# Node tiles and the small pack loaded from ScalarE's queue, column tiles from SyncE's first instruction on

## The chip, the cores and the metric

The kernel runs on all 8 cores of one Trainium2 chip. Each core computes one graph of the batch, and no data pass between cores. The metric is the device time in microseconds of the slowest core.

## What is computed

For each of 8 graphs with 1024 nodes of width 128 and a weighted, mostly empty adjacency matrix, four graph layers run one after the other. Each is preceded by a layer normalisation with a ReLU, and its result is added to x:

```
h = relu(layernorm(x)); x = x + mlp((1 + eps) * h + adj @ h)
h = relu(layernorm(x)); x = x + relu((D^-1/2 (adj + I) D^-1/2 @ h) @ W.T + b)
h = relu(layernorm(x)); x = x + attention of 8 heads, scores + adj * w_head, masked where adj == 0
h = relu(layernorm(x)); x = x + graph attention of 4 heads (softmax of adj mixed with masked logits), elu, mean
```

This case concerns the start: the loads, the first normalisation, and the first product adj @ h.

## The kernel before

Everything lives in on-chip memory, one graph to a core. The 1024 nodes are 8 tiles of 128 (T = 8). The program is written out per engine, and engines meet at semaphores.

All input loads are issued by SyncE, in one queue, in the order of the code. First comes `xin[:, 0:4, :]`, the first four node tiles, 256 KB (line 360). Then come column tile 0 of the adjacency matrix, `adjT[:, 0, :]`, 512 KB (line 362), the other four node tiles (line 364) and the small pack `small` of 70.5 KB with b2, eps and other short vectors (line 365). Column tiles 1 to 7 follow (line 362), then the `early` weights, the eight row tiles `adjN` of 512 KB each (line 368), and the later weights.

VectorE waits for `x_loaded[0]` and takes the statistics of node tiles 0 to 1 and 2 to 3 (lines 1039 to 1045). GpSimd raises the variance to the power -1/2 (line 416), VectorE makes the coefficients (line 1052), and ScalarE writes the normalised tiles hN (line 486). Node tiles 4 to 7 wait for `x_loaded[1]`. VectorE then waits for `small_loaded`, makes 1 + eps and `identE` (lines 1084 and 1085), and normalises tiles 6 and 7 itself (lines 1057 and 1059).

TensorE first multiplies an identity matrix 11 times as a warm-up (line 749). Then `aggregate(0, ...)` goes over the node tiles m: it waits for column tile m and for hN of tile m and adds two multiplications of 512 columns (line 726); from m = 2 on it adds the own term of tile m - 2 with `identE` (line 719). In the trace each of these multiplications in float32 is two records. The MLP follows (lines 757 and 766), and VectorE adds its result to x at line 1132. VectorE then works on through the second normalisation, the sum of row tile 7 (line 1102) and the row maxima (line 1106).

Of the kernel before, what the change touches and what calls it, by code (L numbers as in the profile page):

```python
# [24 lines left out]
def graph_layers(nc, x_in, adj_rows, adj_cols, small_in, early_in, late_in, turned_in, out, scratch, shifts, rho_row, sizes):  # L25

    _, T, D = x_in.shape
    N = T * P
    C1, H, H3 = sizes["hidden"] // P, sizes["heads"], sizes["gat_heads"]
# [7 lines left out]
    HT = T // 2  # L37
# [87 lines left out]
    with ExitStack() as ctx:  # L125
        def sb(name, shape, dt=F32):
            return ctx.enter_context(nc.sbuf_tensor(name, shape, dt))

        def sem(name):
            return ctx.enter_context(nc.semaphore(name))  # L130
# [13 lines left out]
        small = sb("small_sb", [P, small_in.shape[1]])  # L144
# [52 lines left out]
        xin = sb("xin", [P, T, P])  # L197
# [28 lines left out]
        small_loaded = sem("small_loaded")  # L226
        early_loaded, late_loaded, turned_loaded, x_loaded = sem("early_loaded"), sem("late_loaded"), sem("turned_loaded"), [sem(f"x_loaded{k}") for k in range(2)]
# [82 lines left out]
        def wait_read(eng, *key):  # L310

            u, n = uses[key]
            eng.wait_ge(free[u], n + 2)
# [23 lines left out]
        def freed(ins, *key):  # L337
            return ins.then_inc(free[uses[key][0]], 1)
# [18 lines left out]

        @block.sync
        def _(sp):
            sp.dma_start(xin[:, 0:HT, :], x_in[:, 0:HT, :]).then_inc(x_loaded[0], 16)  # L360
            for t in range(T):
                sp.dma_start(adjT[:, t, :], adj_cols[t]).then_inc(cols_in[t], 16)
                if t == 0:
                    sp.dma_start(xin[:, HT:T, :], x_in[:, HT:T, :]).then_inc(x_loaded[1], 16)
                    sp.dma_start(small[:, :], small_in).then_inc(small_loaded, 16)
            sp.dma_start(early[:, :], early_in).then_inc(early_loaded, 16)
            for t in range(T):
                sp.dma_start(adjN[:, t, :], adj_rows[t]).then_inc(rows_in[t], 16)
            sp.dma_start(late[:, :], late_in).then_inc(late_loaded, 16)
            sp.dma_start(ring[:, 2, 0:turned_in.shape[1]], turned_in).then_inc(turned_loaded, 16)  # L370


            for s in range(2):
                sp.wait_ge((k_part, q_part)[s == 0], PARTS)
                sp.dma_start(scratch[s].rearrange("k r n -> r k n"), parts[:, s, :, :]).then_inc(parts_out, 16)
            sp.wait_ge(parts_out, 32)
            for s, dst in ((0, qs), (1, ks)):
                src = scratch[s].rearrange("k (h d) n -> k d h n", h=H)
                order = (0, 0, 0, 1, 1, 2) if s == 0 else (0, 1, 2, 0, 1, 0)
                for i, k in enumerate(order):  # L380
                    sp.dma_start(dst[i * HD:(i + 1) * HD, :, :], src[k]).then_inc(stacked, 16)
            for c in range(2):
                wait_read(sp, "maxT", c)
                sp.dma_start(shifts[c * 4 * N:(c + 1) * 4 * N].rearrange("(k p) -> k p", p=P), mrow[:, c, :]).then_inc(shift_out, 16)
                sp.wait_ge(shift_out, 16 * c + 16)
                sp.dma_start(qs[KS:KS + 1, 4 * c:4 * c + 4, :].rearrange("a h n -> a (h n)"),
                             shifts[c * 4 * N:(c + 1) * 4 * N].unsqueeze(0)).then_inc(shift_in[c], 16)

            wait_read(sp, "rho")
            sp.dma_start(rho_row.rearrange("(k p) -> k p", p=P), rho_rows).then_inc(rho_out, 16)  # L390
            sp.wait_ge(rho_out, 16)
            for h in range(H3):
                if h == 1:
                    sp.wait_ge(rho_in[0], 16)
                sp.dma_start(rho[h], rho_row[h * N:(h + 1) * N].unsqueeze(0).to_broadcast([P, N])).then_inc(rho_in[h], 16)
            for k, part in enumerate(ACC_PARTS):
                c = slice(part[0], part[-1] + 1)
                sp.wait_ge(out_ready, k + 1)
                sp.dma_start(out[:, c, :], elu_total.rearrange("p (t d) -> p t d", t=T)[:, c, :]).then_inc(x_stored, 16)
            sp.wait_ge(x_stored, len(ACC_PARTS) * 16)  # L400
# [81 lines left out]
        def _(act):  # L482
            def normalise(k, g, src):
                act.wait_ge(ln_coef, group_number(k, g))
                for t in range(LN_GROUPS[k][g][0], min(LN_GROUPS[k][g][1], LN_ACT)):
                    nc.scalar.activation(hN[:, t, :], src[:, t, :], ACT.Relu, bias=nm[:, t:t + 1],  # L486
                                         scale=rstd[:, t:t + 1]).then_inc(h_ready, 1)
# [42 lines left out]
            def shift_row(c):  # L530
                u = wait_full(act, "maxT", c)
                freed(nc.scalar.activation(mrow[:, c, :], u[0:4 * T, 0:P], ACT.Copy), "maxT", c)

            for g in range(3):
                normalise(0, g, xin)
            act.wait_ge(setup_pool, 5)
# [926 lines left out]
```

## Time and profile before

| | |
|---|---|
| median of 3 runs | 321.55 us (321.51 to 321.68) |
| the profiled execution's own time | 320.97 us |
| its span on the slowest core | 319.1 us (cores 316.3 to 319.1) |
| TensorE busy in the span | 282.6 us, 89% |
| VectorE busy in the span | 259.0 us, 81% |
| ScalarE busy in the span | 224.9 us, 70% |
| GpSimd busy in the span | 125.2 us, 39% |
| moved by DMA | 18.09 MB, mean 57 GB/s |

The span is the time from the first to the last instruction of one core in the profiled execution; that execution's time is a little longer. Times in the rows count from the start of the core's span. All cores run the same program, so a core that differs from another differs in waits or in its clock.

### The profile page before, as it was taken

What the parts mean: (1) busy time and instruction counts of PE and PEld (TensorE: products, weight loads), DVE (VectorE), ACT (ScalarE), POOL (GpSimd) and SP (SyncE); (2) the same over time, 40 slices, a digit from 0 to 9 for tenths busy, and PEclk for the clock granted to TensorE, in tenths of its full rate; (3) what the DMA queues carried; (4) which work ended last, traced back from release to release, by engine and by line L of the source; (5) the groups of instructions that cost most, each with busy time, mean ns of one, the idle gap of its engine ahead of it and who ended that gap; (6) DMA issues with size and microseconds to landing.
All of it is one profiled execution on the core that took longest, in us unless ns stands there. A gap on an engine that the chain in (4) does not pass through costs nothing.

```text
span 319.1 us, 4350 instructions; the slowest of 8 cores (316.3 to 319.1 us)
## 1 busy us (share of the span) xinstructions
PE 282.6 (89%) x1589; PEld 157.7 (49%) x1594; DVE 259.0 (81%) x426; ACT 224.9 (70%) x272; POOL 125.2 (39%) x67
## 2 busy tenths in 40 slices
PE   6899999868989899887878778778999999999992
PEld 5346558523434345511111111127544588999992
DVE  1725899678999999999999999967253888999985
ACT  1665678657878786688888888866849656979712
POOL 1591599200000000799887879991760000000000
PEclk9799999999999999999999999999999999999998
DMA  6999500006996000000000000000004500000001
GB/s 163 318 316 333 181 0 3 0 1 202 156 146 89 0 4 0 3 2 0 0 0 4 0 0 3 0 0 2 0 2 94 170 0 2 1 2 0 2 0 66
DMA packets 6872, 18.09 MB, mean 57 GB/s; under 512 B 802, under 2 KB 1346, under 8 KB 6850
## 3 DMA queue, kind: packets, MB, share of 16 engines
q1 hardware_dynamic: 6852, 17.83, 21.7%
q8 instruction: 12, 0.20, 0.3%
q14 instruction: 8, 0.07, 0.1%
HBM read 15.70 MB, written 2.13 MB: 56 GB/s over the span
## 4 chain that ended last, share of the span: by engine, by line
PE 55%; DVE 33%; issue 7%; DMA 2%; ACT 1%; POOL 1%; DVEq 0%; POOLq 0%
PE U L993 18%; PE U L874 9%; PE U L703 8%; DVE ring L1282 7%; DVE ring L1219 7%; DVE U L1227 5%; PE U L726 5%; PE U L942 4%; DVE stat L1106 3%; PE U L948 2%; DMA xin<-x_tiles 2%; PE U L989 2%; DVE st L1039 1%; POOL stat L416 1%; ACT hN L486 1%
## 5 line engine op out<-in xcount | busy, mean ns | idle before, releaser
L1282 DVE SCALAR_TENSOR_TENSOR ring<-pm,col,U 128x1024 f32<-128x1024 f32 x64 | 77.7, 1277 | 3.6 <-PE U L703 3.6
L602 ACT ACTIVATE ring<-ring 128x1024 f32<-128x1024 f32 x64 | 67.7, 1058 | 14.1 <-DVE ring L1282 7.9
L993 PEld LDWEIGHTS U<-stacks,ring 128*128 128x128 f32 x512 | 57.6, 192 | 2.2 <-DVE stacks L1311 1.2
L993 PE MATMUL U<-stacks,ring 128*128 128x129 f32 x512 | 57.8, 275 | 0.4 <-DVE stacks L1311 0.4
L435 POOL TENSOR_SCALAR m<-adjT 128x1024 f32<-128x1024 f32 x8 | 29.1, 3633 | 70.3 <-DVE mneg L1237 69.1
L491 ACT ACTIVATE ring<-U 128x1024 bf16<-128x1024 f32 x48 | 45.4, 1030 | 8.8 <-DVE mx L1217 5.6
L703 PE MATMUL U<-stacks 97*128 97x512 bf16 x128 | 37.5, 384 | 14.8 <-DVE ring L1282 14.0
L858 PE MATMUL U<-adjN,misc 128*128 128x512 bf16 x125 | 35.2, 379 | 5.9 <-DVE mx L1227 2.6
L874 PE MATMUL U<-ring,va 128*32 128x512 f32 x256 | 33.9, 604 | 1.5 <-ACT ring L602 1.5
L726 PE MATMUL U<-adjT,hN 128*128 128x512 f32 x64 | 31.3, 624 | 2.7 <-ACT hN L486 2.6
L703 PEld LDWEIGHTS U<-stacks 97*128 97x128 bf16 x128 | 7.3, 97 | 53.1 <-DVE ring L1282 51.1
L1219 DVE TENSOR_TENSOR ring<-ring 128x1536 bf16<-128x1536 bf16 (+2 forms) x40 | 29.6, 755 | 1.4 <-ACT ring L491 0.8
L863 PE MATMUL U<-adjN,identB 128*128 128x512 bf16 x94 | 28.1, 379 | 0.1
L858 PEld LDWEIGHTS U<-adjN,misc 128*128 128x128 bf16 x128 | 11.5, 97 | 23.4 <-DVE mx L1227 6.1
L440 POOL TENSOR_TENSOR pm<-m,adjT 128x1024 f32<-128x1024 f32 x8 | 19.0, 2377 | 6.9 <-DVEq L1272 6.5
L1380 DVE SCALAR_TENSOR_TENSOR ring<-stacks,td,adjT 128x1024 f32<-128x1024 f32 x16 | 19.9, 1278 | 2.2 <-ACT stacks L654 2.2
L749 PE MATMUL U<-ident 128*128 128x128 f32 x132 | 18.8, 300 | 1.6 <-POOL ident L409 1.6
L416 POOL TENSOR_TENSOR stat<-stat,col 128x4 f32<-128x4 f32 (+1 forms) x10 | 9.3, 932 | 27.3 <-DVE stat L1045 27.3
L749 PEld LDWEIGHTS U<-ident 128*128 128x128 f32 x132 | 18.1, 215 | 2.2 <-POOL ident L409 1.6
L468 POOL TENSOR_TENSOR adjT<-adjT,caT 128x1024 f32<-128x1024 f32 x8 | 19.1, 2443 | 0.1
L441 POOL TENSOR_TENSOR pm<-m,adjT 128x1024 f32<-128x1024 f32 x8 | 19.0, 2378 | 0.0
L726 PEld LDWEIGHTS U<-adjT,hN 128*128 128x128 f32 x64 | 11.8, 200 | 13.8 <-issue 13.8
(177 smaller groups left out, 412.6 us busy)
## 6 DMA issues: line engine op xcount, KB each, us to landing
adjT<-adj_cols SPq DMA_DIRECT2D x8, 512.0 KB, 10.9
adjN<-adj_rows SPq DMA_DIRECT2D x8, 512.0 KB, 17.9
stacks<-scratch_qk_parts SPq DMA_DIRECT2D x12, 256.0 KB, 12.1
scratch_qk_parts<-misc SPq DMA_DIRECT2D x2, 768.0 KB, 4.8
misc<-scratch_rho SPq DMA_DIRECT2D x3, 512.0 KB, 6.4
late_sb<-late SPq DMA_DIRECT2D x1, 900.0 KB, 20.2
xin<-x_tiles SPq DMA_DIRECT2D x2, 256.0 KB, 6.2
tmpT<-scratch_rho SPq DMA_DIRECT2D x1, 512.0 KB, 8.1
```

What stands on the lines that cost most here:

```text
L435: nc.gpsimd.tensor_scalar(m0[:, :], adjT[:, j, :], 0.0, MASKED, ALU.is_equal, ALU.mult).then_inc(m0_ready, 1)
L491: freed(nc.scalar.activation(dst, u[:, :], ACT.Copy), *key)
L602: nc.scalar.activation(ring[:, n % RING, :], ring[:, n % RING, :], ACT.Exp).then_inc(weights, 1)
L703: last = pe.matmul(half(u, i), lhsT, half(rhs, i), start=True, stop=True)
L726: last = pe.matmul(half(u, k), hN[:, m, :], half(adjT[:, m, :], k), start=(m == 0), stop=(m == T - 1 and k == 0), skip_group_check=True)
L749: pe.matmul(U[3][:, 0:P], ident[:, :], ident[:, :], start=True, stop=True)
L858: last = pe.matmul(half(u, i), parts[:, 0, 0, t * P:(t + 1) * P], half(kh[h], i), start=True, stop=t < DIRECT)
L863: last = pe.matmul(half(u, i), identB[:, :], half(maskN[t], i), start=False, stop=True)
L874: last = pe.matmul(pv[32 * h4:32 * h4 + 32, k * HALF:(k + 1) * HALF], va[:, j, HG * g + h4, :], half(ring[:, (b * HG + h4) % RING, :], k), ...
L993: return pe.matmul(acc_of(h, t), ring[:, j, t * P:(t + 1) * P], vals[:, j, h, :], start=(j == 0 and t in (0, 3, 6)), stop=(j == T - 1), sk ...
L1219: ins = V.tensor_tensor(f[:, :, 0:width], f[:, :, 0:width], f[:, :, width:2 * width], ALU.max)
L1282: ins = V.scalar_tensor_tensor(ring[:, n % RING, :], pm[:, bass.ds(sign[h] + (j % 2) * 2 * N, N)], wabs[:, h:h + 1], u[:, :], ALU.mult, AL ...
```

## The change

ScalarE issues the two halves of the node tiles and the small pack, as its first instructions, ahead of its first wait. SyncE no longer issues them, so that it starts with column tile 0 and issues the eight column tiles in a row. Semaphores, destinations and all work on the other engines stay as they were. Lines from 361 on move up by up to four.

```diff
@@ SyncE
         def _(sp):
-            sp.dma_start(xin[:, 0:HT, :], x_in[:, 0:HT, :]).then_inc(x_loaded[0], 16)
             for t in range(T):
                 sp.dma_start(adjT[:, t, :], adj_cols[t]).then_inc(cols_in[t], 16)
-                if t == 0:
-                    sp.dma_start(xin[:, HT:T, :], x_in[:, HT:T, :]).then_inc(x_loaded[1], 16)
-                    sp.dma_start(small[:, :], small_in).then_inc(small_loaded, 16)
             sp.dma_start(early[:, :], early_in).then_inc(early_loaded, 16)
@@ ScalarE
+            act.dma_start(xin[:, 0:HT, :], x_in[:, 0:HT, :]).then_inc(x_loaded[0], 16)
+            act.dma_start(xin[:, HT:T, :], x_in[:, HT:T, :]).then_inc(x_loaded[1], 16)
+            act.dma_start(small[:, :], small_in).then_inc(small_loaded, 16)
             for g in range(3):
                 normalise(0, g, xin)
```

SyncE's queue before, from its first instruction on (`xin` is the node tiles, `adjT` the column tiles, `adjN` the row tiles):

```order
L358 UNCONDITIONAL_BRANCH
L360 DMA xin<-x_tiles 128x512
L362 DMA adjT<-adj_cols 128x1024
L364 DMA xin<-x_tiles 128x512
L365 DMA small_sb<-small 128x141
L362 DMA adjT<-adj_cols 128x1024 x7
L366 DMA early_sb<-early 128x514
L368 DMA adjN<-adj_rows 128x1024 x8
```

The same place in the changed kernel:

```order
L358 UNCONDITIONAL_BRANCH
L361 DMA adjT<-adj_cols 128x1024 x8
L362 DMA early_sb<-early 128x514
L364 DMA adjN<-adj_rows 128x1024 x8
L365 DMA late_sb<-late 128x1800
```

Three transfers have left this queue, and column tiles 0 to 7 stand together at its head.

ScalarE's first instructions in the changed kernel, of which before only those without DMA were there:

```order
L477 UNCONDITIONAL_BRANCH
L530 DMA xin<-x_tiles 128x512
L531 DMA xin<-x_tiles 128x512
L532 DMA small_sb<-small 128x141
L482 ACT_TABLE_LOAD
L482 ACTIVATE hN<-xin,stat 128x128 x6
L536 ACTIVATE stacks<-col 1x8192
L538 ACTIVATE va<-col 128x64x16
```

The three issues stand ahead of the table load, which before was ScalarE's first instruction.

## Rows read from the trace of the kernel before

**Rows 1.** Spans of five of the cores, and their mean granted TensorE clock

```profile
core 0: 319.1 us, clock 0.992
core 1: 318.3 us, clock 0.997
core 3: 318.9 us, clock 0.991
core 6: 318.4 us, clock 0.992
core 7: 316.8 us, clock 0.999
```

**Rows 2.** Timeline of core 0: start us, us, engine, line, what, [idle before]

```profile
0.72 1.28 ACT L486 ACT_TABLE_LOAD   x1 [0.72 <-PEq L1453]
0.73 0.38 SPq L360 DMA_DIRECT2D xin<-x_tiles  x1
1.17 0.42 SPq L362 DMA_DIRECT2D adjT<-adj_cols  x1
1.62 5.06 PE L749 MATMUL U<-ident 128*128 128x128 f32 x22 [1.62 <-POOL ident L409]
6.47 0.49 DVE L1039 BATCH_NORM_STATS2 st<-xin 128x6 f32<-128x128 f32 x2 [6.47 <-DMA xin<-x_tiles]
...
8.65 1.78 ACT L486 ACTIVATE hN<-xin,stat 128x128 f32<-128x128 f32 x4 [6.64 <-DVE stat L1052]
9.28 7.08 PE L726 MATMUL U<-adjT,hN 128*128 128x512 f32 x12 [2.60 <-ACT hN L486]
...
11.13 0.29 DVE L1085 TENSOR_SCALAR identE<-ident,col 128x128 f32<-128x128 f32 x1
12.98 0.29 DVE L1059 TENSOR_SCALAR hN<-hN 128x256 f32<-128x256 f32 x1
...
16.20 0.38 PE L719 MATMUL U<-identE,hN 128*128 128x128 f32 x2
```

**Rows 3.** Core 0 in stretches: engines' busy us, granted clock, DMA share, GB/s

```profile
0.00:6.00 6.00, 4.38 (x20) 4.38 (x21) 0.00 (x0) 1.28 (x1) 0.79 (x9) 1.00 0.52 100
6.00:7.00 1.00, 0.68 (x4) 0.39 (x2) 0.49 (x2) 0.00 (x0) 0.00 (x0) 1.00 1.05 358
7.00:8.00 1.00, 0.00 (x0) 0.00 (x0) 0.81 (x5) 0.00 (x0) 0.29 (x1) 1.00 1.01 353
10.30:13.50 3.20, 3.20 (x5) 1.26 (x4) 2.16 (x13) 1.26 (x4) 1.10 (x2) 0.50 1.01 296
```

**Rows 4.** Timeline of core 7

```profile
3.87 0.49 DVE L1039 BATCH_NORM_STATS2 st<-xin 128x6 f32<-128x128 f32 x2 [3.87 <-DMA xin<-x_tiles]
9.86 3.70 PE L726 MATMUL U<-adjT,hN 128*128 128x512 f32 x8 [1.02 <-DMA adjT<-adj_cols]
...
34.88 1.22 DVE L1102 TENSOR_REDUCE stat<-adjN 128x1 f32<-128x1024 f32 x1 [0.40 <-DMA adjN<-adj_rows]
36.61 1.22 DVE L1106 TENSOR_REDUCE stat<-adjN 128x1 f32<-128x1024 f32 x1
```

**Rows 5.** Core 7 in stretches, columns as in Rows 3

```profile
0.00:3.10 3.10, 1.48 (x7) 1.48 (x8) 0.00 (x0) 1.28 (x1) 0.79 (x9) 1.00 0.25 84
0.00:5.00 5.00, 3.38 (x16) 3.38 (x17) 0.95 (x6) 1.28 (x1) 0.79 (x9) 1.00 0.50 116
5.00:6.00 1.00, 1.00 (x8) 0.91 (x7) 0.82 (x6) 0.00 (x0) 0.71 (x1) 1.00 0.86 287
```

**Rows 6.** Timeline of VectorE on core 0

```profile
30.59 0.42 DVE L1132 TENSOR_TENSOR x<-xin,U 128x256 f32<-128x256 f32 x1 [2.96 <-PE U L766]
...
38.91 1.22 DVE L1106 TENSOR_REDUCE stat<-adjN 128x1 f32<-128x1024 f32 x1
```

**Rows 7.** Timeline of VectorE on core 1

```profile
36.25 1.22 DVE L1102 TENSOR_REDUCE stat<-adjN 128x1 f32<-128x1024 f32 x1 [1.48 <-DMA adjN<-adj_rows]
```

**Rows 8.** Core 3 in one stretch, columns as in Rows 3

```profile
71.00:74.40 3.40, 3.40 (x10) 1.20 (x9) 1.93 (x4) 1.24 (x2) 0.00 (x0) 0.50 1.02 376
```

## Prediction

> **What bounds the kernel now.** I began with the list of cores [rows 1], because the time is that of the slowest one. They differ by 2.7 us: core 7 ends at 316.8 with a mean granted clock of 0.999, core 0 at 319.1 with 0.992. So something that only some cores suffer sets the time, and it shows in the clock of TensorE.
>
> The timeline of core 0 from its start shows where [rows 2]. The first half of the node tiles, xin[0:4] (I call it x0), is issued at 0.73 us and VectorE starts on it at 6.47. ScalarE normalises the first tile at 8.65, and TensorE, whose 11 warm-up multiplications ended at 6.68 (1.62 plus 5.06), starts the aggregation at 9.28, after 2.60 us of idling. Of that aggregation the stretch from 10.3 to 13.5 ran at a granted clock of 0.50 [rows 3], so at 1.2 GHz in place of 2.4. VectorE then waits for TensorE at 30.59 and from there works without a gap to the row maxima at 38.91 [rows 6]. Nothing between 6.47 and 30.59 waits for a transfer on this path, so on core 0 each us of x0's landing is a us of the end.
>
> Core 7 is the other kind [rows 4]. There x0 is used at 3.87, the clock stays whole, and TensorE waits 1.02 us for a column tile, until 9.86. It ends 2.3 us ahead of core 0, and what holds it is the column tiles first and row tile 7 later (0.40 us of waiting before 34.88). On core 1 that last wait is 1.48 us, until 36.25 [rows 7], and the core ends at 318.3 [rows 1]. Core 3 reads 318.9 although it too is an early one: it had a stretch at 0.50 much later, from 71.0 to 74.4 [rows 8].
>
> So the slowest core is one on which x0 lands late. Core 6, with 318.4 and 0.992, is the fastest of that kind [rows 1].
>
> **The change, part by part.** It moves three transfers from SyncE's queue to ScalarE's. Nothing is computed otherwise and no byte is added.
>
> *Three issues on ScalarE.* An issue takes 0.38 to 0.42 us on SyncE [rows 2]; three take 1.2. ScalarE's table load of 1.28 us, now at 0.72, then ends near 3.3. The first activation is at 8.65 on core 0, and its data are there at 3.87 at the earliest, with statistics still between [rows 2, 4]. Cost 0. If that cover were gone it would be 1.2 us.
>
> *SyncE's queue, three issues shorter.* Column tile 0 is issued at 0.73 in place of 1.17, and what follows the small pack by three issues, 1.2 us, sooner. Core 0's aggregation waits for no column tile [rows 2], so nothing comes of it there; core 7 can gain from its 1.02 us, but does not set the time. From 6 us on the engines move 350 to 360 GB/s [rows 3], so the order of issue no longer decides, only bytes do: row tile 7 has the same bytes ahead of it and lands at most 0.44 us sooner.
>
> *x0 beside column tile 0.* This is the term. Before, x0 (256 KB, 262 thousand bytes) had the engines to itself ahead of the first column tile. Now it shares them. If the two queues are served in turn, x0 is done when it and an equal number of rows of the column tiles have moved: both have 128 rows, so all of column tile 0 (524 thousand bytes), together 786. Core 0 moved 600 in its first 6.00 us (100 GB/s) and then 358 GB/s [rows 3], so 786 is reached at 6.52. Today x0 is used at 6.47 [rows 2], when about as much has moved: in the slow first microseconds column tile 0 already runs beside the last pieces of x0. That is why I expect little. Downward: the stream may start 0.44 earlier, so 6.1, or 0.35 gained. Upward: on core 7 x0's own 262 thousand had moved by 3.10 (84 GB/s [rows 5]), and VectorE started at 3.87 [rows 4]; with such 0.8 between bytes and start core 0 would start at 7.3, 0.85 lost. I take 0.25, the middle.
>
> *The early cores.* On core 7, 786 is reached at 5.72 (580 in 5.00 us, then 287 GB/s [rows 5]) instead of x0's use at 3.87, a loss of 1.9 or more. TensorE would then start near 8.7 to 9.3, like core 0, idle as long, and may get the half clock too. Those cores become like the slow ones; they don't set a new time, but the slowest is now picked from eight instead of four. Of a spread of 0.7 (318.4 to 319.1 [rows 1]) I give that 0.05.
>
> *x1 and the small pack.* By bytes they come later too: 2.1 million instead of 1.1 before the small pack is in, near 10.2 by the 600 at 6.00 and 353 GB/s after. VectorE takes the pack just before 11.13, and what it makes of it is first used by TensorE at 16.20; tiles 6 and 7 are normalised by 13.27 (12.98 plus 0.29) and used after 16.20 [rows 2]. Cover about 3 us or more. Cost 0. With x0 as late as before, the first to suffer beyond it would be the aggregation's fifth node tile.
>
> A rule of the Trainium skill bears on this, DMA: Bandwidth & Descriptors, section Issuing engines are not separate DMA queues: transfers issued from different engines run on the same 16 DMA engines and interleave, and one saves only the issuing time. By it the change would be worth 0 on core 0, where no issue is waited for; the sum by shared bytes gives 0.25. No run of the kernel before has two queues, so the trace can't decide between them.
>
> **Sum.** 0.25 plus 0.05 is 0.3 us. The profiled execution took 320.97 with a span of 319.1; the median of the runs is 321.55, 0.58 above it. I add to both: span 319.4, profiled time 321.3, **median 321.85**, or 321.9. A difference under 0.2%, 0.64 us, is about what this kernel's measurement can't tell from none.
>
> **Rivals.**
> *Column tiles go first (slower).* If SyncE's ring gets more than its turn, x0 is in only when column tiles 0 and 1 are, 1,311 thousand bytes: 600, then 358 and 353 GB/s, at 8.0 on core 0 [rows 3]. That is 1.5 us on the path: 323.1. For it: column tile 0 is now issued first or at the same time and its rows are twice as long. Against it: ScalarE can issue x0 at the same moment as SyncE issues tile 0, and tile 1 only an issue later. It decides from 0.64 us on, so from x0 used at 7.1.
> The Trainium skill's page DMA: Bandwidth & Descriptors, section Queues, rings and completion order, has each engine alternate between queues by whole packets of about 9 to 17 descriptors. One tile puts 8 rows on each of 16 engines, so by that rule up to two column tiles could pass first, which is this rival; no row of before shows it.
>
> *x0 escapes the slow microseconds (faster).* If a ring of its own gets x0 through on all cores as on core 7, use at 3.87, the half-clock stretch goes and column tiles bound the start. Core 0 would gain up to 2.8 us at the aggregation. But row tile 7 then decides, as on core 1 with 318.3, or a late half-clock stretch, as on core 3 with 318.9 [rows 1, 7, 8]. The slowest core would be near 318.3: 0.8 us gained, 320.75; without these two, 316.8, 2.3 gained, 319.2. For it: ScalarE issues x0 as early as SyncE did. Against it: more bytes compete in just the microseconds in which 100 GB/s is all that moves. It decides from 0.64 us gained, x0 used before 5.8 on all cores.
>
> *The change doesn't act.* ScalarE would have to issue after its table load, 1.28 us later. The order of instructions has the three issues first, so I leave this out.
>
> **How the numbers follow.** Little change, by the shared bytes: 0.50, with its own range from -0.35 to +0.9, so 321.2 to 322.45. Column tiles first: 0.32. Escape: 0.18. Of the forecast's half, its upper end (over 0.64) is slower: some 0.06, and none of it is faster by so much. The slow rival keeps 0.02 and the fast one 0.01 for a result within the bound. So faster 0.17, same 0.47, slower 0.36. The range goes down to the row-tile bound of the faster case, 320.7, and up to the slow rival's 323.1 and a little, 323.2; outside are the full gain below and two late tiles plus a longer half clock above, together under 0.2.
>
> **What would show it.** Core 0's kind of core: VectorE's first statistics at 6.1 to 7.3, the aggregation 2.8 us behind. Cores of core 7's kind should be gone: first statistics past 5.7 everywhere, TensorE idle over 2 us and a clock near 0.992 on nearly all. VectorE at most briefly idle for x1 and for the small pack, no wait of the aggregation for node tiles 4 to 7, and column-tile waits gone. I am wrong if x0 is used before 5 us on the slowest core, or after 7.5, or if the slowest core is set by row tile 7.

## The result, and the profile after

The changed kernel takes 323.67 us (median of 5 runs, 323.29 to 323.74) against 321.55 before: a ratio of 1.0065, with a 95% interval of 1.0051 to 1.0079. The prediction was 321.9 with a range of 320.7 to 323.2, so it missed above. The profiled execution took 323.62 us with a span of 321.8; that of before, 320.97, lay 0.58 under its own median, so the two spans differ by 2.7 where the medians differ by 2.12. In some executions of any of these kernels the cores of one die show a lower granted clock and the time is some per cent longer; every time, median and ratio here leaves these out.

The list of cores of the changed kernel, us and mean granted clock of TensorE:

```profile
core 0: 319.2 us, clock 0.991
core 1: 320.5 us, clock 0.996
core 2: 319.2 us, clock 0.991
core 3: 321.4 us, clock 0.987
core 4: 319.5 us, clock 0.990
core 5: 321.8 us, clock 0.987
core 6: 319.9 us, clock 0.997
core 7: 321.7 us, clock 0.987
```

The fast core of before (316.8 in [rows 1]) is gone, and three cores show 0.987, which none of the five cores of [rows 1] had.

The start of core 5, the slowest, in time order, to be laid beside [rows 2]:

```profile
0.72 0.41 ACTq L530 DMA_DIRECT2D xin<-x_tiles  x1
0.73 4.87 SPq L361 DMA_DIRECT2D adjT<-adj_cols  x8
1.62 5.05 PE L748 MATMUL U<-ident 128*128 128x128 f32 x22 [1.62 <-POOL ident L405]
...
8.06 0.49 DVE L1038 BATCH_NORM_STATS2 st<-xin 128x6 f32<-128x128 f32 x2 [8.06 <-DMA xin<-x_tiles]
10.87 8.31 PE L725 MATMUL U<-adjT,hN 128*128 128x512 f32 x12 [4.21 <-ACT hN L482]
12.53 0.15 DVE L1083 TENSOR_SCALAR col<-small_sb 128x1 f32<-128x1 f32 x1
14.57 0.29 DVE L1058 TENSOR_SCALAR hN<-hN 128x256 f32<-128x256 f32 x1
19.02 0.39 PE L718 MATMUL U<-identE,hN 128*128 128x128 f32 x2
```

x0 was issued no later than before, 0.72 against 0.73, but VectorE starts on it at 8.06 in place of 6.47: 1.59 us. The first three node tiles of the aggregation then take 8.15 us (10.87 to 19.02) in place of 6.92 (9.28 to 16.20): 1.23 more. Together 2.82.

The same core in stretches (us, busy time of the engines, granted clock, DMA share, GB/s), as [rows 3]:

```profile
0.00:6.00 6.00, 4.38 (x20) 4.38 (x21) 0.00 (x0) 1.28 (x1) 0.79 (x9) 1.00 0.61 108
6.00:7.00 1.00, 0.67 (x4) 0.39 (x2) 0.00 (x0) 0.00 (x0) 0.00 (x0) 1.00 0.89 248
7.00:8.00 1.00, 0.00 (x0) 0.00 (x0) 0.00 (x0) 0.00 (x0) 0.00 (x0) 1.00 1.02 360
9.90:13.30 3.40, 2.43 (x3) 1.17 (x4) 2.12 (x15) 1.76 (x4) 1.42 (x3) 0.51 0.96 318
13.30:16.70 3.40, 3.40 (x5) 1.33 (x4) 2.83 (x7) 2.75 (x3) 2.10 (x2) 0.50 0.99 307
```

The bandwidth did not fall over the first 6 us: 108 GB/s against 100. From 6 to 7 it was lower, 248 against 358, so that by 8.00 the core had moved 1,256 thousand bytes against 1,311 in [rows 3], which is 0.15 us at 360 GB/s. What changed is above all whose bytes they were, and the half clock (1.2 GHz in place of 2.4) now holds from 9.9 to 16.7, twice as long as before.

VectorE on core 5, where the MLP's result is added:

```profile
33.40 0.42 DVE L1131 TENSOR_TENSOR x<-xin,U 128x256 f32<-128x256 f32 x1 [4.13 <-PE U L765]
```

It is 2.81 us behind the same step in [rows 6], and the spans differ by 2.7. Between these two cores all of the difference therefore arises before 19 us and is carried to the end.

When VectorE first works on x0, in us from the core's start, in one profiled execution of each kernel:

| kernel | core 0 | 1 | 2 | 3 | 4 | 5 | 6 | 7 |
|---|---|---|---|---|---|---|---|---|
| before | 6.47 | 3.94 | 5.98 | 3.98 | 4.09 | 6.04 | 5.79 | 3.87 |
| changed | 6.59 | 7.80 | 6.85 | 7.85 | 6.88 | 8.06 | 6.63 | 8.29 |
| column tiles only after x0 | 3.80 | 3.74 | 3.82 | 3.78 | 3.90 | 3.87 | 3.85 | 3.79 |
| one queue, column tile 0 first | 7.51 | 7.09 | 7.54 | 6.28 | 6.86 | 7.27 | 7.36 | 6.74 |
| x1 and small pack on ScalarE | 4.62 | 6.69 | 4.60 | 6.55 | 4.36 | 5.77 | 4.14 | 6.18 |
| queues exchanged | 7.84 | 6.56 | 7.37 | 6.33 | 7.24 | 7.84 | 7.96 | 6.35 |
| x1 and small pack ahead of column tile 0 | 4.17 | 3.88 | 3.74 | 4.18 | 3.92 | 3.95 | 4.15 | 3.94 |

### The profile page after: what moved, and what is told of

It is laid out like the page before. It is cut to its first block, busy times and chain, and to the rows that moved or that the text cites. A ratio compares the mean times of both kernels' runs of the same rounds, so it can differ in the third digit from the quotient of the medians.

```text
span 321.8 us, 4355 instructions; the slowest of 8 cores (319.2 to 321.8 us)
## 1 busy us (share of the span) xinstructions
PE 284.3 (88%) x1594; PEld 158.1 (49%) x1594; DVE 258.9 (80%) x426; ACT 225.2 (70%) x272; POOL 125.1 (39%) x67
## 4 chain that ended last, share of the span: by engine, by line
PE 55%; DVE 33%; issue 6%; DMA 2%; ACT 1%; POOL 1%; DVEq 0%; POOLq 0%
PE U L992 17%; PE U L873 9%; PE U L702 8%; DVE ring L1281 7%; DVE ring L1218 7%; DVE U L1226 5%; PE U L725 5%; PE U L941 4%; DVE stat L1105 3%; PE U L947 2%; DMA xin<-x_tiles 2%; PE U L988 2%; DVE st L1038 1%; POOL stat L412 1%; ACT hN L482 1%
## 5 line engine op out<-in xcount | busy, mean ns | idle before, releaser
L725 PE MATMUL U<-adjT,hN 128*128 128x512 f32 x64 | 32.5, 644 | 4.3 <-ACT hN L482 4.2
```

The lines of the kernel that those rows point to most:

```text
L725: last = pe.matmul(half(u, k), hN[:, m, :], half(adjT[:, m, :], k), start=(m == 0), stop=(m == T - 1 and k == 0), skip_group_check=True)
```

## The experiments

Two theories stood for the late x0. S, sharing: the column tiles' rows take turns with x0's on the same 16 engines. Q, queue: ScalarE's queue as such starts later or moves more slowly. A third, K, says that the late x0 costs twice, because TensorE, idle for longer, starts its aggregation at the half clock. Whether that makes the changed kernel lose more than the kernel before, which has half-clock stretches too, is taken up after the runs. Ratios are to the kernel before, run on the same chip in the same rounds.

**Column tiles only after x0.**

```diff
         def _(sp):
+            sp.wait_ge(x_loaded[0], 16)
             for t in range(T):
```

> The changed kernel, but SyncE waits for the first half of the node tiles (x0) before it issues the first column tile, so x0 has no column tile beside it. Theory S (sharing: x0 is late because the 16 engines serve column-tile rows in turn with its own): VectorE's first statistics come at 3.8 to 4.5 us on all cores, as on core 7 before, in place of 6.6 to 8.3. Theory Q (ScalarE's queue itself starts late or slowly): 5.5 us or later, with the column tiles away. Both: column tiles are issued some 3 us later, so the stream of row tiles ends about 3 us later too, row tile 7 near 38 to 39, and VectorE waits for it; the total is no measure of x0 here and comes out near 321 to 324 by either.

Measured: 322.73 us (321.97 to 324.32), ratio 1.0058 (1.0037 to 1.0078). VectorE on core 6 and the first issue of a column tile there:

```profile
3.85 0.49 DVE L1039 BATCH_NORM_STATS2 st<-xin 128x6 f32<-128x128 f32 x2 [3.85 <-DMA xin<-x_tiles]
```

```profile
3.84 4.47 SPq L362 DMA_DIRECT2D adjT<-adj_cols  x8
```

x0 is there at 3.74 to 3.90 us on all eight cores, through ScalarE's queue. That queue isn't slow; Q falls, and S stands. The run also shows that the two kinds of core of before are not two kinds of x0 load: with nothing beside it, x0 takes the same time on each. The total is no gain, since TensorE now waits for column tile 0 until 7.8 to 9.5.

**One queue, column tile 0 first.**

```diff
-            sp.dma_start(xin[:, 0:HT, :], x_in[:, 0:HT, :]).then_inc(x_loaded[0], 16)
             for t in range(T):
                 sp.dma_start(adjT[:, t, :], adj_cols[t]).then_inc(cols_in[t], 16)
                 if t == 0:
+                    sp.dma_start(xin[:, 0:HT, :], x_in[:, 0:HT, :]).then_inc(x_loaded[0], 16)
```

> The kernel before with one edit: SyncE issues column tile 0 ahead of x0, all in its one queue. Theory S: x0 has the same 786 thousand bytes to wait for as in the changed kernel, first statistics at 6.5 to 8, time within 0.3% of the changed kernel, 322.7 to 324. Theory Q: without ScalarE's queue the loss of the changed kernel is gone but for 0.45 us of issue, time 321.5 to 322.3.

Measured: 322.95 us (322.69 to 323.33), ratio 1.0048 (1.0021 to 1.0075). Without any second queue most of the loss is there: 0.48% of the changed kernel's 0.65%, with intervals that overlap. Two queues act on x0 much as a column tile placed ahead of it does.

**Only x1 and the small pack on ScalarE.**

```diff
             for t in range(T):
                 sp.dma_start(adjT[:, t, :], adj_cols[t]).then_inc(cols_in[t], 16)
-                if t == 0:
-                    sp.dma_start(xin[:, HT:T, :], x_in[:, HT:T, :]).then_inc(x_loaded[1], 16)
-                    sp.dma_start(small[:, :], small_in).then_inc(small_loaded, 16)
 ...
+            act.dma_start(xin[:, HT:T, :], x_in[:, HT:T, :]).then_inc(x_loaded[1], 16)
+            act.dma_start(small[:, :], small_in).then_inc(small_loaded, 16)
```

> The kernel before with only the second half of the node tiles (x1) and the small pack moved to ScalarE; x0 stays first in SyncE's queue, ahead of column tile 0. Theory S: x0 now has x1's rows beside it instead of nothing ahead of column tile 0, 524 thousand bytes to its landing instead of 262 but half of what the changed kernel has; first statistics between the two kernels, 5 to 7.3 us on the slowest kind of core, time 321.8 to 323. Theory Q: x0 is on SyncE's queue, so it lands as before, 3.8 and 6.5 us, and the time is 321.0 to 321.8.

Measured: 321.75 us, ratio 1.0015 (1.0001 to 1.0030). x0 comes at 4.14 to 6.69, some 0.3 us later than before on either kind of core. The loss is small. The time lies just below what S expected (321.8 to 323) and just inside what Q did (321.0 to 321.8), so this run doesn't separate them.

**The queues exchanged.** x0, x1 and the small pack stay on SyncE, and ScalarE issues the column tiles.

```diff
         def _(sp):
             sp.dma_start(xin[:, 0:HT, :], x_in[:, 0:HT, :]).then_inc(x_loaded[0], 16)
-            for t in range(T):
-                sp.dma_start(adjT[:, t, :], adj_cols[t]).then_inc(cols_in[t], 16)
-                if t == 0:
-                    sp.dma_start(xin[:, HT:T, :], x_in[:, HT:T, :]).then_inc(x_loaded[1], 16)
-                    sp.dma_start(small[:, :], small_in).then_inc(small_loaded, 16)
+            sp.dma_start(xin[:, HT:T, :], x_in[:, HT:T, :]).then_inc(x_loaded[1], 16)
+            sp.dma_start(small[:, :], small_in).then_inc(small_loaded, 16)
 ...
+            for t in range(T):
+                act.dma_start(adjT[:, t, :], adj_cols[t]).then_inc(cols_in[t], 16)
             for g in range(3):
                 normalise(0, g, xin)
```

> The two queues exchanged: x0, x1 and the small pack alone on SyncE, the column tiles issued by ScalarE as its first instructions, at the same moment. Theory S: the two streams still share the engines, so x0 is late as in the changed kernel, first statistics 6.3 to 8.3 us, time 322.7 to 324. Theory Q: x0 is on the faster queue and lands as before or sooner, 3.8 to 6.5, column tiles late; time 320.5 to 322. ScalarE's eight issues take some 5 us, its table load ends near 7, which costs under 0.5 us by either.

Measured: 325.68 us (three executions, 325.29 to 326.74), ratio 1.0132 (1.0099 to 1.0165). x0 is at 6.33 to 7.96, as late as on ScalarE's queue. It doesn't matter which of the two queues carries x0; it matters that column tiles run beside it. The time is 1.7 us above the upper end of what S expected. On core 2 of this run the aggregation waited for late column tiles:

```profile
24.88 1.98 PE L725 MATMUL U<-adjT,hN 128*128 128x512 f32 x4 [0.37 <-DMA adjT<-adj_cols]
28.31 1.98 PE L725 MATMUL U<-adjT,hN 128*128 128x512 f32 x4 [1.22 <-DMA adjT<-adj_cols]
```

All eight cores have such waits after 20 us, and no core has them of the changed kernel or the kernel before. The row tiles are now in the other queue and can run beside the last column tiles; that they delay them is argued, no run isolates it.

**The changed kernel with 20 warm-up multiplications.**

```diff
-    WARM = (11, 2, 14, 14, 4, 9, 3)
+    WARM = (20, 2, 14, 14, 4, 9, 3)
```

> The changed kernel with 20 warm-up multiplications instead of 11, which at 0.46 us each last until about 10.8 us and fill TensorE's idle time before the aggregation. It asks how much of the loss is the clock. Theory K (the late x0 costs twice, once as a later start and again because TensorE, idle for 2.8 to 4.7 us, runs its first multiplications at the half clock): no stretch at 0.50 at the start on any core, the first three node tiles take 5.2 us instead of 6.9 to 8.3, and the time falls by 2 to 3 us to 320.7 to 321.7. If only the later start costs: time within 0.6 us of the changed kernel's 323.67.

Measured: 322.48 us (320.78 to 323.11), ratio 1.0036 (1.0018 to 1.0055). TensorE on core 0 of this run, and two stretches there:

```profile
1.62 6.37 PE L748 MATMUL U<-ident 128*128 128x128 f32 x40 [1.62 <-POOL ident L405]
10.30 5.39 PE L725 MATMUL U<-adjT,hN 128*128 128x512 f32 x12 [2.31 <-ACT hN L482]
15.53 0.38 PE L718 MATMUL U<-identE,hN 128*128 128x128 f32 x2
```

```profile
9.30:12.70 3.40, 2.40 (x6) 1.23 (x7) 2.19 (x15) 1.75 (x4) 1.41 (x3) 1.00 0.99 321
12.70:16.10 3.40, 3.40 (x10) 1.57 (x10) 2.83 (x8) 2.71 (x3) 2.10 (x2) 1.00 1.02 322
```

The three node tiles take 5.23 us (10.30 to 15.53) in place of 8.15 on the changed kernel's core 5, and 5.22 or 5.23 on all eight cores, so none has a half-clock stretch at the start. The extra multiplications lasted less than I had reckoned (6.37 us for 20, against 5.05 for 11), so 2.31 us of idling were left, and the clock held all the same. x0 is as late as without them, 6.28 to 7.92.

The time expected for K, 320.7 to 321.7, was missed: the profiled execution had 320.78, but it was the lowest of ten. In all ten the slowest core had a mean clock of 0.991 to 0.993. On core 2 of the profiled one that is a later stretch:

```profile
71.60:75.00 3.40, 3.40 (x10) 1.16 (x9) 2.14 (x6) 1.65 (x2) 0.00 (x0) 0.50 1.02 370
```

Such a stretch struck a core of before as well [rows 8]. In this profiled execution, with the start cured, the core that had one was the slowest, 319.0.

**The kernel before with 15 warm-up multiplications.**

```diff
-    WARM = (11, 2, 14, 14, 4, 9, 3)
+    WARM = (15, 2, 14, 14, 4, 9, 3)
```

> The kernel before with 15 warm-up multiplications instead of 11, until about 8.5 us. Theory K: the late cores of before (x0 used near 6.5, start near 9.3) lose their half-clock stretch, 1.7 us; cores with an early x0 wait for column tile 1 until 9.9 anyway and lose little. Then row tile 7 or a later half-clock stretch bounds the slowest core, near a span of 318.3: time 320.3 to 321.0, 0.5 to 1.2 us under before. Otherwise no change within 0.3 us.

Measured: 320.39 us (319.12 to 320.92), ratio 0.9973 (0.9956 to 0.9990), within what K expected. This is faster than both kernels. Core 1 of this run has an x0 as late as before, at 6.30, and yet:

```profile
1.62 6.19 PE L749 MATMUL U<-ident 128*128 128x128 f32 x30 [1.62 <-POOL ident L409]
9.12 5.39 PE L726 MATMUL U<-adjT,hN 128*128 128x512 f32 x12 [1.31 <-ACT hN L486]
14.34 0.38 PE L719 MATMUL U<-identE,hN 128*128 128x128 f32 x2
```

5.22 us in place of the 6.92 in [rows 2]. This core was still the slowest, 318.5, by a stretch at 0.50 from 129.9 to 133.3.

**x1 and the small pack ahead of column tile 0**, all in SyncE's queue.

```diff
             sp.dma_start(xin[:, 0:HT, :], x_in[:, 0:HT, :]).then_inc(x_loaded[0], 16)
+            sp.dma_start(xin[:, HT:T, :], x_in[:, HT:T, :]).then_inc(x_loaded[1], 16)
+            sp.dma_start(small[:, :], small_in).then_inc(small_loaded, 16)
             for t in range(T):
                 sp.dma_start(adjT[:, t, :], adj_cols[t]).then_inc(cols_in[t], 16)
-                if t == 0:
-                    sp.dma_start(xin[:, HT:T, :], x_in[:, HT:T, :]).then_inc(x_loaded[1], 16)
-                    sp.dma_start(small[:, :], small_in).then_inc(small_loaded, 16)
```

> The kernel before with x1 and the small pack issued ahead of column tile 0, all in SyncE's queue: x0 has 0.9 us more before the first column tile is issued. Theory S: x0 is hit less on the late kind of core, first statistics at 4 to 5.8 us in place of 6.5, and column tiles land some 1 us later, so that TensorE starts on column tile 0 near 8 to 9; time 320.5 to 321.8. If x0 is late on those cores for another reason than what follows it in the queue, it stays at 6 to 6.5 and the time at 321.5 to 322.3.

Measured: 321.64 us, ratio 1.0021 (1.0005 to 1.0037). x0 is there at 3.74 to 4.18 on all eight cores; 0.9 us more before the first column tile's issue takes the late kind of core away. So an early x0 alone doesn't make the kernel faster. TensorE now waits for column tile 0, 326 KB further back in the queue, and gets the half clock. The aggregation and one stretch of core 2, then the aggregation of core 1:

```profile
8.92 6.81 PE L725 MATMUL U<-adjT,hN 128*128 128x512 f32 x12 [3.00 <-DMA adjT<-adj_cols]
```

```profile
9.50:11.00 1.50, 1.50 (x3) 0.58 (x2) 1.38 (x6) 1.37 (x3) 0.33 (x1) 0.50 0.90 287
```

```profile
8.62 8.19 PE L725 MATMUL U<-adjT,hN 128*128 128x512 f32 x12 [1.94 <-DMA adjT<-adj_cols]
```

Core 1 is slower still, 8.03 us for the three node tiles, but its rows give a granted clock of 1.00 there; that it ran at the half clock is inferred from how long the multiplications took.

**Two of these orders with more warm-up, and the changed kernel again.** One chip, same rounds.

> The changed kernel once more, on one chip and in the same rounds as the next two, as the measure for them. It should give 323.3 to 323.8, 0.5 to 0.8% over before, with x0 used at 6.3 to 8.3 us on all cores and one or two half-clock stretches on most.

Measured: 323.92 us (323.39 to 324.19), ratio 1.0060 (1.0039 to 1.0080), x0 at 6.28 to 8.56, both a little past what was expected. The loss is the same again, in rounds of its own.

```diff
 x1 and the small pack ahead of column tile 0, as above, and
-    WARM = (11, 2, 14, 14, 4, 9, 3)
+    WARM = (16, 2, 14, 14, 4, 9, 3)
```

> The run with x1 and the small pack ahead of column tile 0, with 16 warm-up multiplications instead of 11, until about 9.0 us. There x0 was used at 3.7 to 4.2 us on all cores, and TensorE waited for column tile 0 until 8.2 to 9.1, so it still idled 1.5 to 3.0 us and five cores ran at the half clock at the start. Theory K: no half clock at the start, time 0.8 to 1.7 us under that run's 321.8: 320.1 to 321.0, near the kernel before with 15 warm-ups (320.4). If the start alone counts: 321.5 to 322.

Measured: 321.32 us, ratio 0.9977 (0.9962 to 0.9992). The time is above the 320.1 to 321.0 expected; the kernel before read 321.95 on this chip, against 321.13 on that of the earlier run, so the ratios are compared. Without the extra warm-up it was 1.0021, so the clock is worth about 0.44% here. It is not better than the kernel before with 15 warm-ups, whose ratio is 0.9973.

```diff
 x1 and the small pack on ScalarE, as above, and
-    WARM = (11, 2, 14, 14, 4, 9, 3)
+    WARM = (15, 2, 14, 14, 4, 9, 3)
```

> The run with x1 and the small pack on ScalarE's queue and x0 first on SyncE's, with 15 warm-up multiplications. Without them it was 0.15% over before, with x0 used at 4.1 to 6.7 us. Theory K: as for the kernel before with 15 warm-ups, the half-clock stretch of the late cores goes; 320.2 to 321.0. It would show whether the partial move is worth anything once the clock is out of the way: under 320.1 if so.

Measured: 321.26 us, ratio 0.9993 (0.9974 to 1.0013): no gain that can be told from none, and above what was expected. Moving even the less urgent two loads to a second queue brings nothing.

**How much of the loss is the clock's.** Over all executions of three runs, spans of cores in us. The last column counts cores whose mean granted clock is under 0.990; one half-clock stretch leaves a core near 0.992, two leave it near 0.987.

| kernel | mean of all cores | mean slowest core | before, same chip and rounds | cores under 0.990 |
|---|---|---|---|---|
| changed | 320.76 | 322.02 | 318.29 and 319.96 | 67% |
| changed, 20 warm-ups | 318.81 | 320.47 | 317.58 and 319.22 | 0% |
| before, 15 warm-ups | 317.06 | 318.43 | 317.58 and 319.22 | 0% |

The changed kernel costs 2.47 us on the mean core and 2.06 on the slowest. With its clock held at the start, 1.23 and 1.25 are left. But holding the clock helps the kernel before as well, by 0.52 and 0.79, so the fair comparison is between the last two lines, both with the clock held and from the same rounds: 1.75 on the mean core and 2.04 on the slowest. So some 0.7 us of the mean core's loss is a longer half clock (a difference taken across two chips). Of the slowest core's loss, which is the kernel's, next to nothing is: it is as large when neither kernel has a half clock at the start, so it is the late x0 itself. On the four later cores of the profiled executions it came at 6.07 on average before and at 8.00 in the changed kernel, 1.93 us later.

## Why the prediction was wrong

**What bounds the kernel** was read rightly: x0's landing goes one to one into the end, on the slowest kind of core. 2.82 us at 19 us became 2.81 at the MLP and 2.7 in the span.

**Three issues on ScalarE, cost 0**: held. They took 0.41 to 0.45 us each, the table load of 1.28 us followed at 2.12, and ScalarE still waited 6.83 us before its first activation on core 5.

**x0 beside column tile 0** is the step that failed, in size. I took 0.25 us with an upper bound of 0.85; on the slowest core it was 1.59, and x0 was used at 8.06, past the 7.5 that I had named as the sign of being wrong. The mechanism was right: with turns at the engines, x0 and column tile 0 finish together. On core 5, times from issue to landing, first of the column tiles and then of the node tiles:

```profile
DMA to landing us min/median/max: 7.1/11.8/15.2
```

```profile
DMA to landing us min/median/max: 7.3/8.2/9.1
```

Column tile 0 can't have landed before 7.8 (0.73 plus 7.1), and x0 landed at 8.0. On all eight cores the shortest time of x0 is 0.1 to 0.2 us above the shortest of the column tiles. But core 5 had moved 648 thousand bytes by 6.00, 896 by 7.00 and some 1,280 by 8.06, so not at 786 but at 1,280. The error was to let the sum of bytes decide. What probably happens is that x0 is there only when the last of the 16 engines has done its rows, while the others go on with other bytes. Before, the same gap stood in my own rows: x0's own 262 against 770 moved when core 0 used it [rows 2, 3]. I read the equality of 786 and 770 as a sign that nothing would change, when it was that gap, and with twice the work ahead of x0 on each engine it stays or grows. That the gap is due to a lagging engine, and grows with the work ahead of x0, is argued from these numbers; no run isolates one, and the cause of the gap stays open.

**The early cores** did become later, as forecast, but not all alike: four cores use x0 at 6.59 to 6.88 and four at 7.80 to 8.29, and the later four are the slowest (320.5 to 321.8). Which cores these are says nothing about early cores of before, as the kinds aren't tied to a core: of cores 0 and 1 the first was late in the kernel before (6.47 and 3.94), and the second in the same order of loads with 15 warm-ups (4.64 and 6.30).

**The clock** had no term in my sum. I wrote that the other cores may get the half clock too; that it might last longer I named only as something beyond the range. On core 5 it did: 4.21 us of idling and half clock from 9.9 to 16.7, where on core 0 before 2.60 of idling had gone with one of half the length. It is worth 1.23 us between these two cores. The length of the idling alone doesn't decide it: on core 6 of the same execution 2.76 us went with 7.64 for the three node tiles, and on core 2 of the run with column tiles only after x0, 2.54 went with 5.23, the time at the full clock. In the time of the kernel this term hardly shows, as the table above says: 2.06 us of loss with it, 2.04 without.

**Column tiles first**, the slow rival, gave 323.1 with 0.32, and by size it was nearest. Its mechanism isn't what happened: column tile 1 was issued at 1.1 at the earliest, so with 7.1 us at the least it landed after 8.2, when x0 was already in use. The Trainium skill's rule of packets of 9 to 17 descriptors per turn (DMA: Bandwidth & Descriptors, section Queues, rings and completion order) would let two tiles pass; core 5 shows x0 landing with the first. The Trainium skill's other rule there, that a second issuing engine saves issue time only (section Issuing engines are not separate DMA queues), agrees with the bandwidth, 108 against 100 GB/s in the first 6 us. By it I had weighed 0 against 0.25, and both were too low: the queues share the engines, and that takes from x0 the head start which one queue had given it.

**x1 and the small pack, cost 0**: held. VectorE took the pack at 12.53 on core 5 without waiting, and the aggregation waited for no later node tile. But the pack was issued at 1.64 and took 10.4 us, so it was in near 12.0 in place of the 10.2 that I had reckoned, only half a microsecond ahead of VectorE.

**Escape** didn't happen: no core used x0 before 6.5.

## What to carry to other kernels

One queue is a priority list. The small load that everything waits for belongs first in it; moving it to a second queue beside large transfers costs it its place, 1.6 us here on the slowest core, though it is issued no later. Don't delay the large load behind it either: with x0 early on all cores, but column tile 0 later, the kernel was no faster. And where TensorE waits for the first data, cost the wait with the clock: 15 warm-up multiplications in place of 11 were worth 0.27%, more than any order of the loads that was tried. Compare two kernels with the clock held in both, before giving a part of their difference to it.

## What was not expected

- With nothing beside it, the first 256 KB are there 3.7 to 3.9 us after a core's start on every core, through ScalarE's queue; first in SyncE's, with column tiles issued 0.44 us behind, they are there at about 4 or about 6. The late ones before were 0, 2, 5 and 6, and the latest ones of the changed kernel 1, 3, 5 and 7: each time one of the pairs 0-1, 2-3, 4-5, 6-7. With x1 and the small pack on ScalarE it was 1, 3, 5 and 7 once more, and in the kernel before with 15 warm-ups 1, 2, 5 and 6. The late ones move fewer bytes: in the first 6 us of the changed kernel 106 to 115 GB/s, against 167 to 184 on the others. The Trainium skill says that the two cores of a pair share one HBM stack's bandwidth (HBM Reference, section Specifications (TRN2)). This fits, but no run here changed what the neighbour does, so it stays open what makes one of the two late.
- The half clock was avoided with 2.31 us of idling left after 20 warm-ups, with 2.93 after 16 and with 2.80 after 15, while 2.60 us after 11 brought it. So the longer warm-up, and not only the shorter idling, kept the clock.
- The granted clock of the rows misses some of it. On cores 1 and 6 of the changed kernel the three node tiles took 7.12 and 7.64 us, with a granted clock of 1.00 from 9.5 to 17. The durations are the surer sign.
- A later half-clock stretch was seen near 71 us on a core of before and one of the changed kernel with 20 warm-ups, and near 130 us with 15. In the last two it was on the slowest core. The other executions weren't profiled; in all ten with 20 warm-ups the slowest core's mean clock, 0.991 to 0.993, fits one such stretch.
